# Attention scores of four heads in one product from four masked key copies, with shared memory and half-wise maxima

## The chip, the cores and the metric

One core of a Trainium2 chip runs the whole program. The metric is the device time of one execution in microseconds (us), the median over the timed executions.

## The reference

64 images of 3 x 96 x 96 are cut into 36 patches each, embedded, and passed through one transformer block. A class token makes 37 tokens per image, so there are 2368 tokens of width 256.

```python
x = layernorm(patches, ln1_g, ln1_b)                    # 768 wide
h = concat(cls, layernorm(x @ W + bias, ln2_g, ln2_b) + pos)
# attention, 16 heads of 16, rotary positions on q and k
n = _layernorm(h)
q, k, v = heads(n @ Wqkv + bqkv)
q = q * cos + rotate_half(q) * sin
k = k * cos + rotate_half(k) * sin
h = h + softmax(q @ k.T / 4) @ v @ Wout + bout          # per image, 37 x 37
# feed-forward, 1024 wide: ternary weights, activations rounded to 8 bits per token
h = h + bitlinear(gelu(bitlinear(_layernorm(h), W1, b1)), W2, b2)
```

## The kernel before

The tokens stand in 19 tiles of 128 (the last has 64). The program has three stages, and each engine runs its own list of instructions, written out by hand, with semaphores between them.

**The pixel stage** runs in steps `s`. In one step PE multiplies tile s-1 by the patch weights (`patch_product`, L421), turns the pixels of tile s (L409), makes q or k of a pair of tiles (`qk_product`, L463, L466), the values of a tile (`value_product`, L439), turns the normalised h (L448) and fetches the position rows (`position_rows`, L400). DVE takes statistics, makes h (`h_first`, L728) and rotates q and k (L799, the exchange at L805, L812); POOL makes inverse roots and adds the rotated halves (L1184, L1187). ACT in each step runs, in this order, `h_out` (L1020), `values_out` (L1030), `h_normal` (L1012), in every second step `keys_out` (L1039), and last `pixels_out` (L1006), whose output `patch_product` of the next step needs. `keys_out(j)` copies 256 tokens of rotated keys into the key canvas `qkT`, twice, each time with a mask that leaves every second head. In steps 11 and 13 ACT also sums the absolute values of the feed-forward weights (L1076, L1079), which SP has loaded over used-up pixel tiles.

**The attention stage** works on 22 groups of three images (the last has one). `scores(p)` (L523) is 32 calls of 32 x 64 or 32 x 37 stationary columns and 74 moving columns: a row group of 32 partitions holds two heads of q, and two masked key copies side by side give the scores of two heads. On PE each float32 call is two matmul records, each with a weight load. The scores of a group fill parts of four PSUM banks. `soften(p)` on DVE takes the maxima of all 16 heads (L872) and subtracts them (L876), 128 x 592 elements in one instruction each. ACT takes the exponential (L1098), DVE the sums and reciprocals (L883, L886), POOL multiplies (L1252) and, between, makes the ternary weights. `turn_probs` (L549) is 8 transposes, ACT evacuates them (L1092), and `attend` (L565) is 24 calls, 48 matmul records. PE's order in a step is `scores(s)`, `attend(s-4)`, `turn_probs(s-3)`. `scores(p)` waits for `s_sub` of group p-1. The first groups are interleaved with the end of the pixel stage (steps 26 to 30), on PE, DVE and ACT alike.

**The feed-forward stage** follows over the 19 tiles; the change leaves its instructions as they are.

Much of the attention stage's memory (`pr`, `vb`, `pT` and others) lies over used-up pixel tiles 6 to 17.

Of the kernel before, what the change touches and what calls it, by code (L numbers as in the profile page):

```python
# [13 lines left out]
ALU = mybir.AluOpType  # L14
# [8 lines left out]
D = 256  # L23
# [17 lines left out]
NW = F * D  # L41


def head_order():


    return [4 * r + 2 * c + e for c in range(2) for r in range(4) for e in range(2)]


def shape_constants():  # L50
# [8 lines left out]
    pmask = (row[:, None] // HD) % 2 == np.arange(2)[None, :]  # L59
# [16 lines left out]
FTAB = 128 + NH + 2 + 2 + 2 + TOK + NT + 1 + D  # L76
# [20 lines left out]
def vit_block(nc, a, out):  # L97
    with ExitStack() as ctx:
# [11 lines left out]
        taken_o = pmask_o + 2  # L110
# [3 lines left out]
        w_in = sb("w_in", [128, KP, D])  # L114
# [13 lines left out]
        yoff = sb("yoff", [128, D])  # L128
# [13 lines left out]
        ximg = sb("ximg", [128, NT + 1, PD])  # L142
        h = sb("h", [128, NT + 1, D])
        qkT = sb("qkT", [128, 6, COLS])
        vsc = nc.dram_tensor("vsc", (COLS + 16, VROW), F32, kind="Internal").ap()

        def carve(region, layout):
# [17 lines left out]
        early = qkT[:, :, :].rearrange("p m c -> p (m c)")  # L165
# [5 lines left out]
        pix = ximg[:, :, :].rearrange("p t n -> p (t n)")  # L171
        GPX = 6 * PD
        w1, w2 = carve(pix[:, 0:GPX], [([2, F], F32), ([8, D], F32)])
        *hd, n2T0, n2T1 = carve(pix[:, 0:GPX], 3 * [([F], F32)] + 2 * [([8, 128], BF16)])
        n2T = (n2T0, n2T1)

        later = carve(pix[:, GPX:NT * PD], 2 * [
            ([HC, PW], F32), ([NH], F32), ([NH], F32), ([NH], F32), ([2, 128], BF16), ([D], F32)]
            + 4 * [([NH, 64], F32)] + 3 * [([3, D], F32)])
        pT, mx, tot, rec, nT, ob = zip(later[:6], later[6:12])  # L180
        pr, vb = later[12:16], later[16:19]

# [13 lines left out]
            "orow v_ready v_evac v_blank v_stored0 v_stored1 v_zero p_zero vb0 vb1 vb2 "  # L196
# [22 lines left out]
        xT = two("xT", [128, KP, 128])  # L219
# [4 lines left out]
        ymid = two("ymid", [128, D])  # L224
        hnT = sb("hnT", [128, 2, 128 * HB])
        vt = two("vt", [128, 2, HC, 2, HD])
        hn = two("hn", [128, D])
        qa = two("qa", [128, 2, 256])
        qb = two("qb", [128, 2, 256])
        qs = sb("qs", [128, 2, 256])  # L230
        def rows(t):
            return RL if isinstance(t, int) and t == NT else 128
# [44 lines left out]
        def ps_s(p):  # L277
            return bass.AP(ps, 0, [[4096, score_rows(p)], [512, 4], [TOK, 4], [1, TOK]])

        ps_w = ps[:, 2, D:D + 2]  # L280
# [22 lines left out]
        def _(sp):  # L303
# [33 lines left out]
            def load_values(p):  # L337

                if p < 3:
                    sp.wait_ge(S["v_zero"], p + 1)  # L340
                else:
                    sp.wait_ge(S["o_ready"], p - 2)
                k = images(p)
                for e in range(2):
                    src = bass.AP(vsc.tensor, PW * p * VROW + e * D, [[VROW, 48], [TOK * VROW, k], [1, D]])
                    sp.dma_start(vb[p % 3][64 * e:64 * e + 48, 0:k, :], src).then_inc(S[f"vb{p % 3}"], 16)

            sp.wait_ge(S["y_scaled"], 6)
            sp.dma_start(w1[:], a["W1"].rearrange("(k p) n -> p k n", p=128)).then_inc(S["ld_f1"], 16)
            sp.dma_start(w2[:], a["W2"].rearrange("(k p) n -> p k n", p=128)).then_inc(S["ld_f2"], 16)  # L350
# [4 lines left out]
            for p in range(3):  # L355
                load_values(p)
            store_values(NT)
            sp.wait_ge(S["v_stored0"], 16 * (NT // 2 + 1))
            for p in range(3, NG):
                load_values(p)  # L360
# [11 lines left out]
        def _(pe):  # L372
# [39 lines left out]
            def patch_product(t):  # L412
                pe.wait_ge(S["x_evac"], t + 1)
                war(pe, "y_scaled", t)
                if t == 16:
                    pe.wait_ge(S["w_rc"], 1)
# [53 lines left out]
            def weight_total():  # L470
                pe.wait_ge(S["w_abs"], 2)
                pe.wait_ge(S["y_scaled"], 13)
# [12 lines left out]
            def patch_step(s):  # L485
                if live(s - 1, NT + 1):
                    if s == 15:
                        weight_total()
# [9 lines left out]
                if live(s - 2, NT + 1):  # L498
                    position_rows(s - 2)

# [11 lines left out]
            def scores(p):  # L512
# [3 lines left out]
                war(pe, "s_sub", p, 1)  # L516
                def product(r, c, i, row0, token0, n):

                    a = PW * p
                    rhs = bass.AP(qkT, qkT[32 * r:32 * r + 32, 2 + c, a + TOK * i:a + TOK * i + TOK].offset,  # L520
                                  [[6 * COLS, 32], [2 * COLS, 2], [1, TOK]])
# [857 lines left out]
```

## Time and profile before

| | |
|---|---|
| timed executions | 314.68 and 317.25 us, median 315.96 |
| profiled execution | 311.74 us, its span 309.5 us |
| granted TensorE clock | 0.983 of full speed over the span |
| busy share of the span | PE 88%, DVE 79%, POOL 58%, ACT 54% |

PE is TensorE's matmuls, PEld its weight loads, DVE is VectorE, ACT ScalarE, POOL GpSimd, SP the engine that issues most DMAs. Times in the timeline count from the start of the span.

### The profile page before, as it was taken

Reading aid. Unit: us, or ns where it says so; the run is one execution under the profiler, and the core shown is the slowest. Engines: PE = TensorE matmul, PEld = TensorE weight load, DVE = VectorE, ACT = ScalarE, POOL = GpSimd, SP = SyncE. Lnnn points to the kernel's source line nnn. Section 1 sums busy time; section 2 is a strip of 40 time slices with the busy share of each in tenths; the row PEclk is TensorE's granted clock in tenths of the full one; section 3 lists DMA queues with packets and bytes.
Section 4 is the critical chain, followed back from the end, with each engine's and each line's share of the span. In section 5 each row is a group of like instructions: output and inputs, shape, how many; then the busy total and the mean of one; then the engine's idle time right before and its main releaser. Section 6 shows DMA issues by size and latency. Waiting matters only on the chain.

```text
span 309.5 us, 9583 instructions
## 1 busy us (share of the span) xinstructions
PE 273.9 (88%) x3788; PEld 220.8 (71%) x3796; DVE 244.6 (79%) x616; ACT 168.1 (54%) x270; POOL 180.0 (58%) x314
## 2 busy tenths in 40 slices
PE   8999989999999997997966678779987899999865
PEld 7888777878887875676755566668755688876544
DVE  0978989878878787879766666657779999999981
ACT  0342442464325333444644455455736999999993
POOL 0356865775566564875465557432587877777610
PEclk9999999999999999999799999987999999999999
DMA  6799880100100101123522242222100011110102
GB/s 207 245 314 399 305 277 34 37 36 34 68 36 35 36 34 68 68 104 90 115 71 75 68 118 82 80 80 80 54 3 2 0 35 36 36 36 34 36 34 76
DMA packets 18987, 27.67 MB, mean 89 GB/s; under 512 B 1984, under 2 KB 13184, under 8 KB 18944
## 3 DMA queue, kind: packets, MB, share of 16 engines
q1 hardware_dynamic: 18224, 26.18, 25.9%
q10 hardware_dynamic: 720, 0.90, 1.1%
q8 instruction: 30, 0.49, 0.7%
q14 instruction: 13, 0.11, 0.1%
HBM read 19.76 MB, written 7.31 MB: 87 GB/s over the span
## 4 chain that ended last, share of the span: by engine, by line
PE 38%; DVE 27%; issue 18%; POOL 6%; ACT 6%; DMA 4%; DVEq 0%; SPq 0%; ACTq 0%; POOLq 0%
PE ps L523 7%; PE ps L421 6%; PE ps L549 6%; PE ps L463 6%; DVE ximg L944 4%; POOL rs L1174 4%; PE ps L565 4%; DVE steps_of L921 3%; PE ps L439 3%; DVE ximg L876 2%; DVE ximg L872 2%; DVE st L679 2%; DMA qkT<-in_offsets 2%; DVE st L734 2%; DVE ymid L699 2%
## 5 line engine op out<-in xcount | busy, mean ns | idle before, releaser
L1174 POOL TENSOR_TENSOR rs<-rs,nhalf 128x1 f32<-128x1 f32 (+1 forms) x76 | 50.3, 662 | 51.2 <-DVE rs L745 31.9
L421 PE MATMUL ps<-w_in,xT 128*128 128x256 f32 (+1 forms) x228 | 52.9, 382 | 1.7 <-ACT xT L1006 1.2
L421 PEld LDWEIGHTS ps<-w_in,xT 128*128 128x128 f32 (+1 forms) x228 | 41.2, 187 | 8.8 <-ACT xT L1006 2.3
L1252 POOL TENSOR_TENSOR ximg<-ximg 128x592 f32<-128x592 f32 (+1 forms) x22 | 26.4, 1199 | 36.1 <-DVE ximg L886 36.1
L1012 ACT ACTIVATE hn<-h,nmr,rs 128x256 f32<-128x256 f32 (+1 forms) x19 | 11.4, 600 | 57.9 <-POOL nmr L1201 57.9
L463 PE MATMUL ps<-hnT,w_qk 128*128 128x256 f32 (+1 forms) x160 | 39.0, 373 | 0.6 <-DVE qs L805 0.6
L872 DVE TENSOR_REDUCE ximg<-ps 128x16 f32<-128x592 f32 (+1 forms) x22 | 16.8, 766 | 21.8 <-PE ps L523 21.8
L463 PEld LDWEIGHTS ps<-hnT,w_qk 128*128 128x128 f32 x160 | 26.7, 190 | 5.9 <-issue 1.2
L523 PE MATMUL ps<-qkT 32*37 32x74 f32 (+1 forms) x1360 | 23.2, 248 | 7.4 <-issue 4.3
L523 PEld LDWEIGHTS ps<-qkT 32*64 32x64 f32 (+1 forms) x1360 | 18.4, 129 | 13.3 <-issue 13.3
L549 PE MATMUL ps<-tab,ximg 128*128 128x128 f32 (+1 forms) x176 | 26.0, 294 | 1.9 <-issue 1.9
L1092 ACT ACTIVATE ximg<-ps 128x444 f32<-128x444 f32 (+1 forms) x44 | 21.3, 528 | 10.4 <-PE ps L549 10.3
L944 DVE SCALAR_TENSOR_TENSOR ximg<-ps,steps_of,wide 128x1024 f32<-128x1024 f32 (+1 forms) x19 | 24.2, 1274 | 1.2 <-issue 1.2
L1139 ACT ACTIVATE ximg<-ximg,magic,steps_of 128x1024 f32<-128x1024 f32 (+1 forms) x19 | 23.6, 1240 | 2.1 <-DVE steps_of L935 2.0
L921 DVE TENSOR_REDUCE steps_of<-ximg 128x1 f32<-128x1024 f32 (+1 forms) x19 | 22.9, 1206 | 1.4 <-ACT ximg L1134 1.3
L622 PE MATMUL ps<-tab,ximg 128*128 128x128 f32 (+1 forms) x152 | 19.7, 272 | 4.6 <-ACT ximg L1146 4.6
L565 PE MATMUL ps<-ximg 128*32 128x37 f32 x1024 | 16.0, 203 | 8.6 <-issue 8.1
L549 PEld LDWEIGHTS ps<-tab,ximg 128*128 128x128 f32 (+1 forms) x176 | 20.5, 149 | 3.2 <-issue 2.2
L728 DVE SCALAR_TENSOR_TENSOR h<-ymid,rs,ps 128x256 f32<-128x256 f32 (+1 forms) x19 | 9.1, 480 | 17.3 <-PE ps L400 11.2
L679 DVE BATCH_NORM_STATS2 st<-ximg 128x6 f32<-128x384 f32 (+1 forms) x38 | 19.2, 547 | 4.0 <-DMA ximg<-in_x 4.0
L1084 ACT ACTIVATE qkT<-ps 128x222 f32<-128x222 f32 (+1 forms) x22 | 7.7, 352 | 26.9 <-PE ps L565 26.9
L565 PEld LDWEIGHTS ps<-ximg 128*32 128x32 f32 x1024 | 12.6, 112 | 13.3 <-issue 12.3
(110 smaller groups left out, 652.9 us busy)
## 6 DMA issues: line engine op xcount, KB each, us to landing
ximg<-in_x SPq DMA_DIRECT2D x18, 384.0 KB, 11.5
ximg<-vsc SPq DMA_DIRECT2D x42, 144.0 KB, 2.9
vsc<-vt SPq DMA_DIRECT2D x18, 256.0 KB, 2.0
out<-ximg SPq DMA_DIRECT2D x18, 128.0 KB, 1.7
ximg<-in_W SPq DMA_DIRECT2D x2, 1024.0 KB, 6.3
qkT<-in_W SPq DMA_DIRECT2D x2, 384.0 KB, 4.2
wide<-in_rows SPq DMA_DIRECT2D x1, 640.0 KB, 11.7
qkT<-in_offsets ACTq DMA_DIRECT2D x1, 512.0 KB, 5.2
```

Source lines behind the costliest of these rows:

```text
L421: mm = pe.matmul(dst[0:n, :], xT[t % 2][:, k, 0:n], w_in[:, k, :], start=(k == 0), stop=(k == KP - 1))
L463: pe.matmul(dst[:, m, 0:n], w_qk[:, k, c0:c0 + 128], hn_canvas(2 * j, n)[:, k, :], start=(k == 0), stop=False)
L523: return pe.matmul(dst.rearrange("p (e t) -> p e t", e=2), qkT[32 * r:32 * r + 32, c, a + token0:a + token0 + n], rhs, start=True, stop=True)
L549: mm = pe.transpose(ps[:, b, 128 * g:128 * g + n], flat[0:n, at0:at0 + 128], (in_order if n == 128 else ident)[0:n, 0:n])
L565: mm = pe.matmul(ps_out(p % 2)[32 * c:32 * c + 32, m, TOK * i:TOK * i + TOK], vb[p % 3][:, i, 2 * HD * g:2 * HD * g + 2 * HD], pT[p % 2][: ...
L679: v.bn_stats(st[t % 2][0:n, j, :], ximg[0:n, t, PD // 2 * j:PD // 2 * (j + 1)]).then_inc(S["x_stat"], 1)
L872: v.tensor_reduce(mx[u][0:n, :].rearrange("p (r h) -> p r h", r=4), ps_s(p), AX.X, ALU.max).then_inc(S["s_max"], 1)
L921: v.tensor_reduce(sc[j % 8][0:n, c:c + 1], src[0:n, :], AX.X, ALU.max, apply_absolute_value=True).then_inc(S[f"{x}_amax"], 1)
L944: v.scalar_tensor_tensor(out=hd[t % 3][0:n, :], in0=ps_f[0:n, :], scalar=sc[t % 8][0:n, 6:7], in1=fb1[0:n, :], op0=ALU.mult, op1=ALU.add). ...
L1139: act.activation(hd[t % 3][0:n, :], hd[t % 3][0:n, :], ACT.Identity, bias=magic[0:n, :], scale=sc[(t + 3) % 8][0:n, 5:6]).then_inc(S["f_rn ...
L1174: pool.tensor_tensor(rs[u][0:n, i:i + 1], rs[u][0:n, i:i + 1], nhalf[0:n, :], ALU.pow).then_inc(S[done], 1)
L1252: pool.tensor_tensor(x, x, rec[u][0:n, :].unsqueeze(2).to_broadcast([n, NH, TOK]), ALU.mult).then_inc(S["s_norm"], 1)
```

## The change

**Scores.** `qkT` grows from 6 to 10 slabs of 2368 columns. `keys_out` makes four masked copies, each with one head in four. A row group is now 64 partitions with four heads of q, and one call has four key copies side by side: 16 calls of 64 rows, 64 or 37 stationary and 148 moving columns take the place of 32 calls of 32 rows and 74 moving columns. The heads stand in their natural order.

**Halves.** `s_ready`, `s_max` and `s_sub` count halves of two banks. DVE runs two maxima and two subtractions of 128 x 296 elements; a half of `scores(p)` waits only for the subtraction of the same half of group p-1.

**Memory.** The canvas now covers the first pixel tiles (up to tile 12), and the feed-forward weights lie behind it. `pr` takes the place of the patch weights and the turned pixels, `pT`, `nT` and `ob` that of the turned h and the rotation buffers, and `vb` has two buffers in place of three. So the weights are loaded after `y_scaled` of tile 17 (in SP's list between the stores of value tiles 8 and 9) and no longer after tile 5; their absolute values are summed after ACT's steps 23 and 25, and `weight_total` on PE comes at step 27 between `scores(1)` and `scores(2)`. `load_values(p)` waits for `attend(p-2)`.

```diff
-                for e in range(2):
+                act.wait_ge(S["x_stat"], 2 * ((3 * COLS + at0 + n - 1) // PD) + 2)
+                for e in range(4):
                     ins = act.activation(qkT[:, 2 + 2 * e:4 + 2 * e, at0:at0 + n], qa[1][:, :, 0:n], ACT.Copy,
                                          scale=tab[:, pmask_o + e:pmask_o + e + 1])
...
-                war(pe, "s_sub", p, 1)
...
+                def product(q, i, row0, token0, n):
+
+                    a, c, r0 = PW * p, q // 2, q % 2 * 64
+                    rhs = bass.AP(big, qkT[r0:r0 + 64, 2 + c, a + TOK * i:a + TOK * i + TOK].offset,
+                                  [[CANVAS, 64], [2 * COLS, 4], [1, TOK]])
+                    dst = ps[row0:row0 + n, q, 0:4 * TOK]
+                    return pe.matmul(dst.rearrange("p (j t) -> p j t", j=4),
+                                     qkT[r0:r0 + 64, c, a + token0:a + token0 + n], rhs, start=True, stop=True)
 
                 for c in range(2):
+                    both = (2 * c, 2 * c + 1)
+                    if p:
+                        pe.wait_ge(S["s_sub"], 2 * p - 1 + c)
                     if images(p) == 3:
...
+                        for q in both:
+                            product(q, 1, 0, 0, 64)
+                            product(q, 1, 64, TOK - 10, 64)
+                        for q in both:
+                            product(q, 2, 64, 2 * TOK, TOK)
+                            mm = product(q, 0, 0, 0, TOK)
...
+                    mm.then_inc(S["s_ready"], 1)
...
+                for c in range(2):
+                    v.wait_ge(S["s_ready"], 2 * p + 1 + c)
+                    v.tensor_reduce(quads[:, c], ps_s(p, c), AX.X, ALU.max).then_inc(S["s_max"], 1)
                 war(v, "p_turned5", p, 4)
...
+                for c in range(2):
+                    v.wait_ge(S["s_max"], 2 * p + 1 + c)
+                    v.tensor_tensor(probs[:, c], ps_s(p, c), quads[:, c].unsqueeze(3).to_broadcast([n, 2, 4, TOK]),
+                                    ALU.subtract).then_inc(S["s_sub"], 1)
...
-                if s == 11:
+                if s == NT + 5:
                     act.wait_ge(S["ld_f1"], 16)
                     act.activation(w1t[:, :, :], w1[:, :, :], ACT.Abs, accum_out=wabs[:, 0:1]).then_inc(S["w_abs"], 1)
-                if s == 13:
+                if s == NT + 7:
...
+                if t == 8:
+                    sp.wait_ge(S["y_scaled"], NT)
+                    sp.dma_start(w1[:], a["W1"].rearrange("(k p) n -> p k n", p=128)).then_inc(S["ld_f1"], 16)
+                    sp.dma_start(w2[:], a["W2"].rearrange("(k p) n -> p k n", p=128)).then_inc(S["ld_f2"], 16)
```

## Rows read from the trace of the kernel before

**Rows 1.** The page: engines' busy time with recorded instructions, and one DMA queue.

```profile
PE 273.9 (88%) x3788; PEld 220.8 (71%) x3796; DVE 244.6 (79%) x616; ACT 168.1 (54%) x270; POOL 180.0 (58%) x314
...
q8 instruction: 30, 0.49, 0.7%
```

**Rows 2.** Busy time by engine in three stretches: pixel stage, its end, groups 5 to 20.

```profile
55.88:108.90 53.02, 52.24 (x284) 43.72 (x282) 43.42 (x138) 23.42 (x45) 33.91 (x56) 1.00 0.11 41
...
119.73:138.10 18.37, 15.90 (x136) 12.08 (x136) 13.93 (x29) 8.59 (x19) 12.96 (x18) 1.00 0.21 80
...
153.70:214.87 61.17, 46.00 (x1922) 38.12 (x1922) 39.43 (x65) 31.46 (x66) 30.61 (x27) 0.94 0.29 82
```

**Rows 3.** PE's timeline in the pixel stage: start, duration, instruction, [idle before it].

```profile
89.00 2.75 PE L421 MATMUL ps<-w_in,xT 128*128 128x256 f32 x12
...
95.86 2.86 PE L421 MATMUL ps<-w_in,xT 128*128 128x256 f32 x12 [0.30 <-ACT xT L1006]
...
102.36 2.75 PE L421 MATMUL ps<-w_in,xT 128*128 128x256 f32 x12
```

**Rows 4.** ACT's timeline in the pixel stage, and its sum over the first weight.

```profile
61.37 1.90 ACT L1076 ACTIVATE w1t<-ximg 128x2048 bf16<-128x2048 f32 x1
...
93.28 0.60 ACT L1012 ACTIVATE hn<-h,nmr,rs 128x256 f32<-128x256 f32 x1 [3.54 <-POOL nmr L1201]
93.79 1.32 ACT L1039 ACTIVATE qkT<-qa,tab 128x512 f32<-128x512 f32 x2
95.02 0.79 ACT L1006 ACTIVATE xT<-ps 128x768 f32<-128x768 f32 x1
```

**Rows 5.** DVE's timeline at the end of the pixel stage.

```profile
127.83 0.69 DVE L799 TENSOR_TENSOR qa<-ps,tab 128x512 f32<-128x512 f32 x1 [0.92 <-ACT qkT L1039]
```

**Rows 6.** PE's timeline in the attention stage.

```profile
156.29 0.53 PE L565 MATMUL ps<-ximg 128*32 128x37 f32 x35 [1.36 <-issue]
...
168.45 0.36 PE L565 MATMUL ps<-ximg 128*32 128x37 f32 x17 [1.49 <-issue]
...
169.77 0.94 PE L523 MATMUL ps<-qkT 32*64 32x74 f32 x64
170.72 0.53 PE L565 MATMUL ps<-ximg 128*32 128x37 f32 x37
172.41 0.33 PE L565 MATMUL ps<-ximg 128*32 128x37 f32 x11 [1.15 <-issue]
172.67 1.09 PE L549 MATMUL ps<-tab,ximg 128*128 128x128 f32 x8
173.69 0.94 PE L523 MATMUL ps<-qkT 32*64 32x74 f32 x64
```

**Rows 7.** PE's timeline where `attend` runs without a gap.

```profile
196.85 0.65 PE L565 MATMUL ps<-ximg 128*32 128x37 f32 x48
197.42 1.10 PE L549 MATMUL ps<-tab,ximg 128*128 128x128 f32 x8
```

**Rows 8.** PE's timeline late in the attention stage.

```profile
207.03 1.00 PE L523 MATMUL ps<-qkT 32*64 32x74 f32 x34
...
209.83 1.97 PE L549 MATMUL ps<-tab,ximg 128*128 128x128 f32 x8
211.73 1.30 PE L523 MATMUL ps<-qkT 32*64 32x74 f32 x64
```

**Rows 9.** DVE's timeline of one group.

```profile
170.76 0.78 DVE L872 TENSOR_REDUCE ximg<-ps 128x16 f32<-128x592 f32 x1 [1.68 <-PE ps L523]
171.57 0.78 DVE L876 TENSOR_TENSOR ximg<-ps,ximg 128x592 f32<-128x592 f32 x1
172.26 0.76 DVE L883 TENSOR_REDUCE ximg<-ximg 128x16 f32<-128x592 f32 x1
```

**Rows 10.** Groups of DVE instructions by shape: busy us, mean ns of one | idle before.

```profile
L921 DVE TENSOR_REDUCE steps_of<-ximg 128x1 f32<-128x1024 f32 x18 | 21.7, 1206 | 0.9 <-ACT ximg L1134 0.8
...
L921 DVE TENSOR_REDUCE steps_of<-hn 128x1 f32<-128x256 f32 x18 | 7.0, 390 | 1.1 <-POOL hn L1293 1.1
```

More of the change, by code:

```diff
@@ L41 @@
 NW = F * D
+CANVAS = 6 * COLS + (NT + 1) * PD
 def head_order():
-    return [4 * r + 2 * c + e for c in range(2) for r in range(4) for e in range(2)]
+    return list(range(NH))
 def shape_constants():
@@ L127, in vit_block @@
         g1s = sb("g1s", [128, KP])
-        yoff = sb("yoff", [128, D])
+        back = sb("back", [128, 3 * D])
+        yoff = back[:, 0:D]
         hot = sb("hot", [K3, COLS], BF16)
@@ L217, in two @@
             return [sb(f"{name}{u}", shape, dt) for u in range(2)]
-        xT = two("xT", [128, KP, 128])
+        xT = [front[:, KP * (D + 128 * u):KP * (D + 128 * (u + 1))].rearrange("p (k c) -> p k c", c=128) for u in range(2)]
         st = two("st", [128, 4, 6])
@@ L223, in vit_block @@
         nmr = two("nmr", [128, 2])
-        ymid = two("ymid", [128, D])
-        hnT = sb("hnT", [128, 2, 128 * HB])
+        ymid = [back[:, D * (1 + u):D * (2 + u)] for u in range(2)]
+        turned = sb("turned", [128, 2 * 128 * HB])
+        hnT = turned[:, :].rearrange("p (k c) -> p k c", k=2)
         vt = two("vt", [128, 2, HC, 2, HD])
         hn = two("hn", [128, D])
-        qa = two("qa", [128, 2, 256])
-        qb = two("qb", [128, 2, 256])
+        spun = sb("spun", [128, 4 * 512])
+        qa, qb = ([spun[:, 512 * (v + u):512 * (v + u + 1)].rearrange("p (m c) -> p m c", m=2) for u in range(2)]
+                  for v in (0, 2))
         qs = sb("qs", [128, 2, 256])
+        pr = carve(front[:, :], 3 * [([NH, 64], F32)]) + [pr3]
+        vb = [sb("vb0", [128, 3, D]), back[:, :].rearrange("p (i d) -> p i d", i=3)]
+        mx, tot, rec = (two(name, [128, NH]) for name in ("mx", "tot", "rec"))
+        pT0, = carve(turned[:, :], [([HC, PW], F32)])
+        pT1, nT0, nT1, ob0, ob1 = carve(spun[:, :], [([HC, PW], F32)] + 2 * [([2, 128], BF16)] + 2 * [([D], F32)])
+        pT, nT, ob = (pT0, pT1), (nT0, nT1), (ob0, ob1)
         def rows(t):
@@ L358, in _ @@
             sp.wait_ge(S["v_stored0"], 16 * (NT // 2 + 1))
-            for p in range(3, NG):
+            for p in range(2, NG):
                 load_values(p)
@@ L499, in patch_step @@
                     position_rows(s - 2)
+                if s == NT + LAG:
+                    weight_total()
             pe.wait_ge(S["cset"], 1)
@@ L537, in scores @@
-                mm.then_inc(S["s_ready"], 1)
+                        for q in both:
[4 more added lines that the diff above has]
+                            mm = product(q, 0, 0, 0, TOK)
+                    else:
+                        for q in both:
+                            mm = product(q, 0, 0, 0, TOK)
+                    mm.then_inc(S["s_ready"], 1)
@@ L1261, in _ @@
             ins.then_inc(S["p_zero"], 1)
-            for u in range(3):
-                patch_step(NT + 5 + u)
-                pool.memset(vb[u][:, :, :], 0.0).then_inc(S["v_zero"], 1)
+            patch_step(NT + 5)
+            pool.memset(vb[0][:, :, :], 0.0).then_inc(S["v_zero"], 1)
+            patch_step(NT + 6)
+            pool.wait_ge(S["h_ready"], NT + 1)
+            pool.memset(vb[1][:, :, :], 0.0).then_inc(S["v_zero"], 1)
+            patch_step(NT + 7)
             patch_step(NT + 8)
```

89 lines of the change are left out of this document (31 added, 58 removed).

## The prediction, made before the changed kernel ran

> **What bounds the kernel now.** I read the busy shares first, then busy time by stretch, then the timelines of PE and ACT where the change reaches them. The shares [rows 1] only say that PE leads. The stretches [rows 2] say more. In the pixel stage PE is busy 52.24 of 53.02 us: whatever makes PE wait there is paid in full. In groups 5 to 20 (16 group periods, 61.17 us, so 3.82 us a group) PE is busy 46.00, DVE 39.43, ACT 31.46, POOL 30.61: nobody is full, and the timeline has to say what holds the pace.
>
> In that timeline [rows 6] the reader is to see a hole inside `attend`, a run of independent matmuls: 37 matmuls, 1.15 us of nothing ("issue", no semaphore), then the other 11. The holes end at 156.29, 160.40, 164.16, 168.45 and 172.41, on average 4.03 us apart (three of the five stand in [rows 6]). And they wander: in the group before it the hole has 31 matmuls ahead of it and 17 behind, here 37 and 11, 6 further on. A group has 120 matmuls, so the hole comes every 126 matmuls, or 252 recorded instructions with their weight loads. The page has a queue that moves "instruction" packets: 30 of them, against 3788 + 3796 recorded PE instructions, which is 253 each [rows 1]. I read the two together: PE's instructions arrive in blocks, and a block costs 4.03 us from one arrival to the next however fast PE gets through it. The bound now is a count of instructions: 240 recorded ones a group give 240/252 x 4.03 = 3.84 us, against 3.82 measured.
>
> The Trainium skill ("Runtime: NRT & Kernel Launch", Instruction fetch mechanics) has blocks of 256 instructions, fetched by the sequencer's own queue while it executes the block before, and calls the cost of a boundary mostly hidden. The trace agrees on the block and not on the cost: 1.15 to 1.49 us per boundary stand open. If the rule held here, the holes would be something else and would stay; that is the last rival below.
>
> **The change part by part.**
>
> *Scores, instructions.* 64 matmuls and 64 loads a group become 32 and 32. A group then has 176 recorded instructions, and the block limit falls to 176/252 x 4.03 = 2.81 us.
>
> *Scores, columns.* Today a group of PE without holes is scores to attend 0.95 us (169.77 to 170.72), attend to turn 0.57 us [rows 7], turn to scores 1.02 us (172.67 to 173.69) [rows 6]: 2.54 us. No matmul of 64 rows and 148 columns stands in this trace. The nearest row for moving columns is the patch product, 12 matmuls of 256 columns in 2.75 us, 229 ns each, 0.895 ns a column [rows 3]; so 74 columns take 66 ns and 148 take 132. Today 64 matmuls over 8 tiles of the array would stream for 8 x 66 = 0.53 us, and take 0.95: the tiles do run side by side, with 0.42 us of issue and tail. The new form has 4 tiles: 32 matmuls over 4 are 8 x 132 = 1.06 us. Half of the issue cost goes, so I take 1.30 us, 0.35 more than today. Ends: 0.70 us if issue alone counts (half the instructions), 2.3 us if only two of the four tiles run at once (16 x 132 plus tail). I take 1.30 because the present form is at 8-fold overlap and differs in nothing but tile height. PE's own group is then 2.89 us.
>
> *What is left of the holes.* Block time 4.03 against own time of 252 instructions, which depends on what falls into the block: one whole group (2.89) plus 76 instructions more. If those are of `attend` it is 2.89 + 0.46 = 3.35, a hole of 0.7; with `turn_probs` and scores in it, 4.6 to 4.9, no hole. Walking twelve blocks through a group in steps of 76 gives holes of 0.67, 0.48, 0.12, 0.12, 0.68 and 0.37 in six of them, 0.20 a block, 0.14 a group. So a group takes 3.03 us. Ends: 2.81 and, by the columns' upper end, 3.9.
>
> *Halves on DVE.* The two reduces over 256 and 1024 elements [rows 10] give 390 and 1206 ns, 1.06 ns an element and 118 ns fixed, so a half of 296 is 0.43 us; two are 0.87 against 0.78. I use the same for the subtraction: at most +0.2 us a group. Independent instructions even overlap (the reduce at 172.26 starts before the subtraction from 171.57 is over [rows 9]). DVE needs 39.43/16 = 2.46 us a group today, 2.7 at most afterwards, under 3.03: hidden. If PE came to 2.6 it would cost up to 0.1. The wait on halves queues PE's `attend` and `turn_probs` behind `scores`, but the half it waits for was subtracted while PE turned the probabilities: nothing.
>
> *POOL, ACT, values.* POOL is busy 1.9 us a group and ACT 2.0 [rows 2], hidden under 3.03. Two value buffers leave about two groups less one `attend`, 5.4 us, for a load that lands in 2.9 us (the page's DMA issues) after some 0.8 us of issue: hidden, up to 0.3 a group if not.
>
> *Attention, sum.* 16 x 3.03 = 48.5 against 61.2: -12.7 us. Ends: 16 x 2.81 is -16.2; 16 x 3.9 is +1.2.
>
> *Key copies in the pixel stage.* In each second step ACT runs `h_normal` (from 93.28, released by POOL), two copies (1.32 us) and then `pixels_out` to 95.81 [rows 4]; PE's patch product starts at 95.86 after 0.30 us of waiting for it [rows 3]. The step with copies takes 6.86 us on PE (89.00 to 95.86), the one without 6.50 [rows 3]. Two more copies put 1.33 us straight between `h_normal` and `pixels_out`, and the slack is already used up. It isn't won back: `position_rows` ends PE's step, `h_first` on DVE follows it, and `h_normal` follows that. This holds for steps 12, 14, 16 and 18: 4 x 1.33 less 0.1 of slack at the last, +5.2 us. Ends: +1.3 if it is a shift paid once, +5.4.
>
> *Sums over the weights.* 1.90 us each on ACT [rows 4], today in steps 11 and 13, where PE doesn't wait for them: nothing won. They move to the end of the pixel stage, along with the copies. From 119.73 to 138.10 ACT is busy 8.59 us of 18.37, 9.8 idle [rows 2]. Into it go four times two copies (5.3) and two sums with their read-outs (4.2), 9.5 us: the idle time is gone, and behind ACT stand the values' evacuation (PE's value product waits for it), DVE's next rotation, which already waited 0.92 us for the copies once [rows 5], and the first exponentials. Following copies, rotation, sum on POOL and copies again from pair to pair, with 2.65 us in place of 1.32, I get the rotation of pair 7 some 3 us late, the first maxima 2.5 us, and group 5's scores +2.7 us. Ends +1 and +5. The weights' loads put 2 MB ahead of the store of value tile 9; loads like these took 5.0 and 7.5 us to land (the queue's issues at 37.8 and 38.2), and `values_out(11)` asks for that store some 11 us later: hidden by about 2 us. `weight_total` and the scales are 0.3 us each, inside the 2.7.
>
> **Sum** against the profiled execution: +5.2 + 2.7 - 12.7 = -4.8 us, 311.74 to 306.9. That execution is 4.2 us under the median of the timed ones (315.96, from 314.68 to 317.25), so the forecast for the median is 315.96 - 4.8 = 311.2 us. What stays the same: the feed-forward stage. 2% either way (309.6 and 322.3) is about what a measurement of this kernel can tell from no change.
>
> **The rivals.**
>
> 1. *The blocks give more, the copies cost less.* If scores don't lengthen and the pixel stage only shifts: attention -14.5 (2.92 us a group), pixel stage +2, its end +1.5: -11, 305. For it: the 6.50 us steps lie 0.1 over the 6.4 us of PE's own work, so there is little to absorb; against it: the wait of 0.30 in the very step with copies.
>
> 2. *Slower: half the overlap of tiles.* If only two of four tiles stream at once, scores take 2.3 us, PE's own group 3.95, longer than a block: 16 x 3.95 = 63.2, +2.0, with +7.9 makes +9.9, 326. It decides from 3.33 us a group on, where attention no longer pays for the 7.9. For it: 4 tiles give the queue fewer independent places. Against it: today's 0.95 us for 64 matmuls.
>
> 3. *The clock falls for longer.* At the lower of the two levels (1.2 in place of 2.4 GHz) the 8 transposes took 1.97 us in place of 1.09, scores 1.30 in place of 0.94 [rows 6, 8], and the group there 4.70 us [rows 8]. It fell twice in this stage, around 148 and 206 us. A later and emptier start of attention could add a long stretch: 30 us at +1 us a group is +9, about 320. Against it: between 155 and 203 us, with PE busy three quarters, it stayed up, and PE will be fuller.
>
> 4. *The holes stay.* If they come with the group and not with the count, a group is 2.89 + 1.28 = 4.17 us, +5.6, total +13.5, 329. Against it: the wandering by 6 matmuls and the 30 packets.
>
> **How the numbers follow.** Forecast (own range 307 to 315) 0.52, rival 1 0.20, rival 2 0.10, rival 3 0.13, rival 4 0.05. Faster by over 2%: a third of the forecast's and nearly all of rival 1, 0.35. Slower by over 2%: rivals 2 and 4 and a third of rival 3, 0.18. The rest, 0.47, within 2%. The range of 8 in 10 leaves out rivals 2 and 4 and the lower part of rival 1: 304 to 321.
>
> **What the changed profile would show.** Scores with 32 matmul records in some 1.3 us; some 25 instruction packets (22 groups x 64 fewer instructions, 1360 in all, are 5 blocks); starts of scores 3.0 us apart, with holes in half of the groups at most; patch steps with copies of 8.2 us beside 6.5; group 5's scores at 153.7 + 7.9 = 161.6. It would be wrong if the hole's distance weren't 4.03 us any more, if scores took 2 us or more, or if PE's wait for ACT in the even steps stayed at 0.3.

## The result and the profile after

The changed kernel took **303.8 us** (median of 11 executions, 303.29 to 307.24), the kernel before 316.79 us (10 executions, 314.63 to 318.38). The ratio is **0.962, with an interval of 0.958 to 0.966**: 12 us faster (13.0 between the medians), where 4.8 were forecast. (A ratio leaves disturbed executions out, so it can lie up to 0.7% beside the quotient of the medians.) The profiled execution took 303.35 us, with a span of 301.5, against 311.74 and 309.5: from profile to profile the gain is only 8.4 us. The difference between 8.4 and 12 is a point of its own below.

First the page: busy time and instructions, and the queue of instruction packets, against [rows 1].

```profile
PE 274.7 (91%) x3108; PEld 221.6 (73%) x3116; DVE 247.1 (82%) x660; ACT 179.1 (59%) x290; POOL 179.0 (59%) x313
...
q8 instruction: 25, 0.41, 0.6%
```

PE's busy time is the same as before (274.7 against 273.9 us) with 680 fewer instructions, in 5 packets fewer, as forecast. So nothing was won in PE's work; what shrank is the time in which PE did nothing.

Then the stretches, cut where PE starts the same work as in [rows 2]: pixel stage, its end up to the scores of group 5, groups 5 to 20. Columns: stretch, its length, then busy time and instructions of PE, PEld, DVE, ACT and POOL, granted clock, DMA share, GB/s.

```profile
56.40:114.36 57.96, 52.20 (x283) 43.45 (x281) 44.56 (x138) 25.14 (x49) 34.17 (x56) 1.00 0.10 37
...
114.36:160.12 45.76, 41.50 (x384) 31.89 (x384) 36.36 (x98) 27.60 (x54) 24.85 (x32) 0.96 0.36 115
...
160.12:207.10 46.98, 45.37 (x1410) 37.69 (x1409) 41.80 (x97) 30.87 (x65) 31.38 (x28) 1.00 0.36 105
```

The middle one of the kernel before, which [rows 2] show only in part, was:

```profile
108.90:153.70 44.80, 39.99 (x543) 30.72 (x543) 37.23 (x87) 17.96 (x38) 26.65 (x34) 0.96 0.26 78
```

| stretch | before | after | difference | forecast |
|---|---|---|---|---|
| before the pixel stage | 55.88 | 56.40 | +0.5 | 0 |
| pixel stage | 53.02 | 57.96 | +4.9 | +5.2 |
| its end | 44.80 | 45.76 | +1.0 | +2.7 |
| groups 5 to 20 | 61.17 | 46.98 | -14.2 | -12.7 |
| the rest | 94.6 | 94.4 | -0.2 | 0 |

**The pixel stage, PE.** Starts of the patch product, as in [rows 3].

```profile
91.96 2.75 PE L428 MATMUL ps<-front 128*128 128x256 f32 x12
...
100.04 2.86 PE L428 MATMUL ps<-front 128*128 128x256 f32 x12 [1.52 <-ACT front L1018]
...
106.54 2.75 PE L428 MATMUL ps<-front 128*128 128x256 f32 x12
```

The step with key copies takes 8.08 us, the one without 6.50. ACT in the same step, as in [rows 4]:

```profile
96.24 0.60 ACT L1024 ACTIVATE hn<-h,nmr,rs 128x256 f32<-128x256 f32 x1 [3.54 <-POOL nmr L1216]
96.75 2.54 ACT L1052 ACTIVATE big<-spun,tab 128x512 f32<-128x512 f32 x4
99.20 0.78 ACT L1018 ACTIVATE front<-ps 128x768 f32<-128x768 f32 x1
```

ACT idles 3.54 us *ahead* of `h_normal`, and then does the copies *behind* it, where `pixels_out` and with it PE wait. The reader is to keep this idle time in mind: the last experiment uses it.

**The attention stage, PE.** One group, and a group with a hole, as in [rows 6].

```profile
165.66 1.24 PE L529 MATMUL ps<-big 64*64 64x148 f32 x32
166.84 0.65 PE L575 MATMUL ps<-spun,back 128*32 128x37 f32 x48
167.41 1.09 PE L559 MATMUL ps<-tab,front 128*128 128x128 f32 x8
168.44 1.24 PE L529 MATMUL ps<-big 64*64 64x148 f32 x32
...
178.06 0.65 PE L575 MATMUL ps<-spun,back 128*32 128x37 f32 x48
180.19 1.03 PE L559 MATMUL ps<-tab,front 128*128 128x128 f32 x8 [1.49 <-issue]
```

Scores to `attend` take 1.18 us, 0.23 more than before; a group 2.78 us (165.66 to 168.44). Holes have become rare: this is the only one of the stretch that the trace marks as "issue", and 1.6 us of the stretch are not PE's (46.98 less 45.37), against 15.2 before.

### The profile page after: what moved, and what is told of

The parts are those of the page before. It is cut to its first block, busy times and chain, and to the rows that moved or that the text cites. A ratio compares the mean times of both kernels' runs of the same rounds, so it can differ in the third digit from the quotient of the medians.

```text
span 301.5 us, 8296 instructions
## 1 busy us (share of the span) xinstructions
PE 274.7 (91%) x3108; PEld 221.6 (73%) x3116; DVE 247.1 (82%) x660; ACT 179.1 (59%) x290; POOL 179.0 (59%) x313
## 4 chain that ended last, share of the span: by engine, by line
PE 41%; DVE 25%; issue 13%; ACT 10%; POOL 5%; DMA 5%; DVEq 0%; SPq 0%; ACTq 0%
PE ps L428 10%; PE ps L529 6%; PE ps L470 6%; PE ps L559 6%; ACT big L1052 5%; DVE big L956 4%; PE ps L575 3%; DVE steps_of L933 3%; PE ps L446 3%; POOL rs L1189 2%; PE ps L418 2%; DMA big<-in_offsets 2%; DVE st L689 2%; DVE spun L967 2%; DMA big<-in_W 2%
## 5 line engine op out<-in xcount | busy, mean ns | idle before, releaser
L428 PE MATMUL ps<-front 128*128 128x256 f32 (+1 forms) x228 | 52.9, 382 | 6.7 <-ACT front L1018 6.2
L428 PEld LDWEIGHTS ps<-front 128*128 128x128 f32 (+1 forms) x228 | 41.1, 187 | 14.0 <-ACT front L1018 7.6
L470 PE MATMUL ps<-turned,w_qk 128*128 128x256 f32 (+1 forms) x160 | 39.5, 377 | 0.0
L470 PEld LDWEIGHTS ps<-turned,w_qk 128*128 128x128 f32 x160 | 27.3, 194 | 5.6 <-issue 1.1
L529 PE MATMUL ps<-big 64*64 64x148 f32 (+1 forms) x680 | 27.4, 291 | 2.0 <-DVE front L889 1.6
L1052 ACT ACTIVATE big<-spun,tab 128x512 f32<-128x512 f32 (+1 forms) x40 | 24.2, 676 | 1.7 <-POOL spun L1202 1.6
L956 DVE SCALAR_TENSOR_TENSOR big<-ps,steps_of,wide 128x1024 f32<-128x1024 f32 (+1 forms) x19 | 24.2, 1276 | 0.7 <-issue 0.7
L1154 ACT ACTIVATE big<-big,magic,steps_of 128x1024 f32<-128x1024 f32 (+1 forms) x19 | 23.5, 1239 | 2.1 <-DVE steps_of L947 2.0
L933 DVE TENSOR_REDUCE steps_of<-big 128x1 f32<-128x1024 f32 (+1 forms) x19 | 22.9, 1207 | 1.8 <-ACT big L1149 1.8
L446 PE MATMUL ps<-w_v,turned 128*128 128x256 f32 (+1 forms) x76 | 20.6, 394 | 2.4 <-ACT vt L1042 2.4
```

The costliest lines, as they stand in the source:

```text
L428: mm = pe.matmul(dst[0:n, :], xT[t % 2][:, k, 0:n], w_in[:, k, :], start=(k == 0), stop=(k == KP - 1))
L446: mm = pe.matmul(ps_v[0:n, :], hn_canvas(t, n)[:, k, :], w_v[:, k, :], start=(k == 0), stop=(k == 1))
L470: pe.matmul(dst[:, m, 0:n], w_qk[:, k, c0:c0 + 128], hn_canvas(2 * j, n)[:, k, :], start=(k == 0), stop=False)
L529: return pe.matmul(dst.rearrange("p (j t) -> p j t", j=4), qkT[r0:r0 + 64, c, a + token0:a + token0 + n], rhs, start=True, stop=True)
L933: v.tensor_reduce(sc[j % 8][0:n, c:c + 1], src[0:n, :], AX.X, ALU.max, apply_absolute_value=True).then_inc(S[f"{x}_amax"], 1)
L956: v.scalar_tensor_tensor(out=hd[t % 3][0:n, :], in0=ps_f[0:n, :], scalar=sc[t % 8][0:n, 6:7], in1=fb1[0:n, :], op0=ALU.mult, op1=ALU.add). ...
```

## The experiments

Medians in us; each ratio is against the kernel before, timed alongside. Runs 1 to 4, 5 to 8 and 9 to 11 were timed together, on three chips, and run 12 on a fourth. The clock is TensorE's granted one, least and greatest of the executions; the last column is what PE did not fill of groups 5 to 20 in the profile. The runs "wide scores only", "wide scores and halves", "two copies" and "half of `attend`" leave out part of the work, so their output is not the reference's; they serve to price a part.

| kernel | median | ratio (95%) | clock | PE empty |
|---|---|---|---|---|
| before again | 313.66 | 0.999 (0.995 to 1.004) | 0.967 to 0.994 | 15.9 |
| wide scores only | 301.14 | 0.960 (0.956 to 0.964) | 0.999 to 1.0 | 3.1 |
| wide scores and halves | 297.01 | 0.947 (0.942 to 0.951) | 0.994 to 1.0 | 0.7 |
| changed, short products added | 321.25 | 1.025 (1.020 to 1.029) | 0.994 to 0.995 | 0.0 |
| changed again | 303.09 | 0.960 (0.957 to 0.963) | 0.994 to 0.999 | |
| changed, two copies | 297.15 | 0.940 (0.936 to 0.944) | 0.994 to 1.0 | 0.9 |
| changed, copies last | 300.40 | 0.952 (0.948 to 0.955) | 0.989 to 0.994 | 2.2 |
| before, half of `attend` | 307.92 | 0.975 (0.970 to 0.979) | 0.972 to 0.989 | 10.2 in 13 groups |
| before, long products added | 314.33 | 1.009 (1.005 to 1.014) | 0.984 to 1.0 | 4.8 |
| changed, two copies on POOL | 305.05 | 0.980 (0.974 to 0.985) | 0.982 to 1.0 | 1.6 |
| changed, two on POOL, two last | 303.61 | 0.974 (0.968 to 0.980) | 0.982 to 0.989 | |
| changed, copies first | 296.37 | 0.948 (0.942 to 0.954) | 0.994 to 1.0 | 0.4 |

**1. The kernel before, again.** No edit.

> The kernel before, unchanged, to see why its timed executions (median 316.79 us) lie 5 us above the one that was profiled (311.74) while those of the changed kernel do not (303.8 against 303.35). Theory A: the granted TensorE clock falls for longer in the timed ones; then each execution's time goes with its granted clock, from 0.983 at 311.7 us down to about 0.96 at 317. Theory B: the blocks of PE instructions arrive more slowly in some executions; then the clock stays near 0.98 at 317 us and a profile of a slow execution shows more than 4.03 us from hole to hole.

Its 12 executions spread from 310.35 to 315.55 us, at clocks from 0.967 to 0.994. Over the 29 executions of the two equal kernels timed here, time and granted clock go together (correlation -0.81): 1.5 us for 0.01 of clock. Beside the later runs the same fit over the kernel before gives 0.7, 1.1 and 2.1 us, so the size is rough. In a second profile, groups 5 to 20 take 59.66 us in place of 61.17:

```profile
153.38:213.04 59.66, 43.72 (x1921) 36.10 (x1921) 39.18 (x65) 31.18 (x66) 30.54 (x27) 1.00 0.30 84
```

The clock did not fall at 206 us this time, and 3.73 us a group is what the blocks alone cost here: the holes stand 3.93 us apart on average, from 3.58 to 4.37. (In the first profile it is 3.99 over all 14 holes, and the 4.03 of the prediction is the mean of its first four distances.) So the time of the kernel before isn't one number, and the clock goes with it, as theory A had it. Which of the two leads is not shown: no execution at a low clock was profiled, and blocks that arrive later would lengthen the holes and could bring the clock down with them.

**2. Wide scores only.** The kernel before, with 16 wide calls whose four key slabs are those of the two copies as they stand, no halves, no new memory plan.

```diff
-                        for r in range(4):
-                            product(r, c, 1, 0, 0, 64)
+                        for q in both:
+                            product(q, 1, 0, 0, 64)
...
+                    rhs = bass.AP(qkT, qkT[r0:r0 + 64, 2, ...].offset, [[6 * COLS, 64], [COLS, 4], [1, TOK]])
```

> The kernel before with its 32 score calls of 32 rows and 74 columns replaced by 16 of 64 rows and 148 columns. Two key copies, the old memory, maxima and subtraction in one piece. The four key slabs that a call reads are the two masked copies of both halves, so the scores are not those of the reference; shapes and counts are those of the change. Block theory: 176 recorded PE instructions a group, so the attention stage gets back most of its 14.2 us; but scores of a group and its maxima and subtraction now follow one another (1.2 + 0.1 + 1.6 + 0.2 = 3.1 us), so about 3.1 us a group, -11 us against the kernel before; pixel stage as before. Rival (the halves carry the gain): a group of 3.6 us or more, -3 us or less.

Groups 5 to 20 take 49.19 us. First PE, then DVE in one group:

```profile
163.08 1.24 PE L523 MATMUL ps<-qkT 64*64 64x148 f32 x32 [0.20 <-DVE ximg L877]
164.26 0.65 PE L566 MATMUL ps<-ximg 128*32 128x37 f32 x48
164.84 1.09 PE L550 MATMUL ps<-tab,ximg 128*128 128x128 f32 x8
166.13 1.24 PE L523 MATMUL ps<-qkT 64*64 64x148 f32 x32 [0.20 <-DVE ximg L877]
```

```profile
164.40 0.78 DVE L873 TENSOR_REDUCE ximg<-ps 128x16 f32<-128x592 f32 x1 [0.50 <-PE ps L523]
165.21 0.78 DVE L877 TENSOR_TENSOR ximg<-ps,ximg 128x592 f32<-128x592 f32 x1
```

A group is now 3.05 us, a closed ring that [rows 6] could not show because the holes covered it: scores (163.08 to 164.40), maxima (to 165.21), subtraction, and the next scores wait for it at 166.13. The halves exist to open this ring. The trace of before does show the wait further on, in groups where the hole comes inside the scores:

```profile
198.69 0.49 PE L523 MATMUL ps<-qkT 32*64 32x74 f32 x22 [0.17 <-DVE ximg L876]
```

**3. Wide scores and halves.** The same with two maxima and two subtractions, each half of scores waiting for its own.

```diff
+                    if p:
+                        pe.wait_ge(S["s_sub"], 2 * p - 1 + c)
```

> As wide_only, and maxima and subtraction in two halves of two banks each, as in the change. Everything but the two further key copies and the new memory. Block theory with halves: 2.94 us a group as in the changed kernel, the pixel stage and its end as in the kernel before, so the changed kernel less what the copies cost (4.9 + 1.0): 6 us under the changed kernel, about 298. Rival (copies cost nothing in the end, a shift): within 1.5 us of the changed kernel.

The same stretch again:

```profile
153.25:199.33 46.08, 45.36 (x1409) 37.83 (x1408) 41.39 (x96) 30.80 (x65) 30.72 (x28) 1.00 0.39 107
```

The stretch of groups 5 to 20 goes from 49.19 to 46.08: the halves are worth 3.1 us here, PE is busy 98%. The median of this kernel is 6 us under that of run 5, as expected, and its span 7.7 us under that of the changed kernel: so much is lost through the two further copies and the new memory plan together.

**4. Short products added to the changed kernel**, to bring the instruction count back.

```diff
+                    if p > 3:
+                        for _ in range(16):
+                            pe.matmul(ps[0:32, 2 * c, 256:258], hot[:, 0:32], pos_rows[:, 0:2], ...)
```

> The changed kernel with 32 tiny bfloat16 matmuls more in each group from group 4 on (111 rows, 32 stationary and 2 moving columns, into unused columns of the score banks): 64 more recorded PE instructions, 240 a group as in the kernel before, for little work. Block theory: groups 5 to 21 go back to 240/252 x 4.03 = 3.84 us, +14 us in all, with holes of 1 us or more marked issue, one in every 126 matmuls. Rival (the holes belong to the 32-row form of the scores, or to waits): only the tiny matmuls' own time is added, some 0.5 us a group, +8 us, and holes stay as rare as in the changed kernel.

PE's timeline, then groups 5 to 20:

```profile
176.59 0.55 PE L538 MATMUL ps<-pos_rows,hot 111*32 111x2 bf16 x16
177.07 0.74 PE L529 MATMUL ps<-big 64*64 64x148 f32 x16
```

```profile
161.47:223.86 62.39, 62.39 (x1924) 50.91 (x1921) 41.72 (x97) 30.86 (x65) 30.54 (x27) 1.00 0.29 80
```

I had sized them wrongly: 16 of two columns took 0.48 us, so PE's own group came to 3.90 us, over the 3.84 of the block. No hole is left where holes of 1 us were expected, and PE's own work explains the time as well as the count does. The run doesn't tell the two apart; run 8 does.

**5. The changed kernel, again.** No edit.

> The changed kernel once more, so that the parts below stand on the same chip beside it. Theory A of the clock (it falls less in the changed kernel, since PE has no long holes): granted clock 0.988 to 1.0 in all executions, a spread of some 4 us against 8 us for the kernel before, and a ratio near 0.965. Rival: the spread and the ratio were one chip's; ratio 0.975 or more.

Six executions within 1.5 us (302.5 to 303.98) at 0.994 to 0.999, while the kernel before alongside ran at 0.966 to 0.978 and took 314.44 to 317.65.

**6. Two copies.** `keys_out` writes e = 0 and 1 only.

```diff
-                for e in range(4):
+                for e in range(2):
```

> The changed kernel with two key copies in place of four; the last two of the four slabs hold what was there before, so half of the scores are not those of the reference. Memory and counts as in the change. Theory (copies paid in full between h_normal and pixels_out): steps with copies go back from 8.1 to 6.86 us, 4 x 1.25 = 5 us, and the end of the pixel stage wins 0.5 to 1 more: 5.5 to 6 us under the changed kernel. Rival (a shift paid once): 1 to 2 us under it.

The pixel stage:

```profile
55.84:108.90 53.06, 52.16 (x283) 43.42 (x281) 43.45 (x136) 19.91 (x41) 33.81 (x56) 1.00 0.11 41
```

The pixel stage is back at 53.06 us, its end falls from 45.76 to 43.58, attention is unchanged at 46.82. The two copies cost 5.9 us of the median and 7.7 of the span. The new memory plan costs nothing measurable: this kernel stands at 293.8 us of span, as does run 3, which has the old plan and its copies at the old cost.

**7. Copies last.** `keys_out` behind `pixels_out`.

> The changed kernel with one line moved: in each of ACT's steps the four key copies come behind pixels_out and no longer ahead of it. The output is the reference's. Theory: PE no longer waits for pixels_out in the steps with copies; all pixel steps are 6.4 to 6.5 us, 4 x 1.6 = 6.5 us less, and the copies have until the rotation two steps later; 6 us under the changed kernel, 0.945 to 0.95 of the kernel before. Rival: the wait moves to the next step's h_out and values_out, for which PE's value product and the turn of h wait; then 2 us or less are won.

ACT, then PE, behind the pixel stage:

```profile
120.99 2.54 ACT L1052 ACTIVATE big<-spun,tab 128x512 f32<-128x512 f32 x4
```

```profile
124.21 1.16 PE L446 MATMUL ps<-w_v,turned 128*128 128x256 f32 x4 [3.28 <-ACT vt L1042]
```

The pixel stage wins 4.6 us (53.35), and the end gives 1.2 back (46.92): there the copies stand ahead of the evacuation of the values, and PE waits 3.28 us. Groups 5 to 20 take 0.9 us more (47.91), and no row here says why. Against the changed kernel of run 5 2.7 us are left, where 6 were expected: nearer to the rival.

**8. Half of `attend` left out of the kernel before**, in groups 4 to 17.

```diff
-                for m in range(2):
+                for m in range(2 if p < 4 or p > NG - 5 else 1):
```

> The kernel before with half of attend's calls left out in groups 4 to 17 (the second half of the heads isn't attended there), scores unchanged in the 32-row form: 48 fewer recorded PE instructions a group, 192 in place of 240. Block theory: 192/252 x 4.03 = 3.07 us a group, so the holes shrink or vanish and 14 groups win 0.7 us each, -8 to -10 us, though only 0.3 us of PE's own time a group is taken away. Rival (the holes belong to the 32-row form of the scores): holes of 1.2 us a group stay and at most 0.3 us a group is won, -4 us.

PE's timeline:

```profile
172.13 0.66 PE L523 MATMUL ps<-qkT 32*37 32x74 f32 x36 [0.49 <-issue]
172.73 0.41 PE L565 MATMUL ps<-ximg 128*32 128x37 f32 x24
173.07 1.09 PE L549 MATMUL ps<-tab,ximg 128*128 128x128 f32 x8
174.57 0.89 PE L523 MATMUL ps<-qkT 32*64 32x74 f32 x58 [0.40 <-DVE ximg L876]
176.50 0.33 PE L523 MATMUL ps<-qkT 32*37 32x74 f32 x6 [1.04 <-issue]
```

From one hole to the next PE runs 36 + 24 + 8 + 58 = 126 matmuls, as in [rows 6]. A group now has 96 matmuls, and the holes wander by 30 a group in place of 6. So they come by count, whatever the work is; only their distance varies, from 3.72 to 5.87 us a block here. A group takes 3.35 us (13 in 43.58), 0.38 to 0.47 under the full one (3.73 and 3.82); my figure of 3.07 was too low, since the ring of run 2 (waits of 0.40 on the subtraction), a hole of 2.50 us and the half-clock stretch behind it come in. The median is 7.8 us under the kernel before, just short of the 8 to 10 of the block theory; the rival allowed 4.

**9. Long products added to the kernel before**, 8 of 256 bf16 columns a group.

```diff
+                    if p > 3 and c == 0:
+                        for _ in range(8):
+                            pe.matmul(ps[:, 0, 256:512], hot[:, 0:128], pos_rows[:, 0:256], ...)
```

> The kernel before with 8 long bfloat16 matmuls (111 rows, 128 stationary and 256 moving columns) ahead of the scores of each group from group 4 on: 16 more recorded PE instructions a group and some 0.9 us more of PE's own time. Block theory: own time is then 3.5 us, the block limit 256/252 x 4.03 = 4.1 us a group, so the padding goes mostly into the holes: +0.3 us a group, +5 us in the profile, although 16 us of work are added. Clock theory (the holes are what lets the granted clock fall, and the falls make the timed executions slower than the profiled one): granted clock up from 0.967-0.994 to 0.99 or more in all executions, so that the timed median rises by 1 to 3 us only. Rival for both (PE's time simply adds): +12 us or more.

PE's timeline of one group:

```profile
174.35 1.03 PE L529 MATMUL ps<-pos_rows,hot 111*128 111x256 bf16 x8 [0.20 <-DVE ximg L879]
175.32 0.99 PE L523 MATMUL ps<-qkT 32*64 32x74 f32 x64
176.24 0.65 PE L568 MATMUL ps<-ximg 128*32 128x37 f32 x48
176.81 1.09 PE L552 MATMUL ps<-tab,ximg 128*128 128x128 f32 x8
178.12 1.03 PE L529 MATMUL ps<-pos_rows,hot 111*128 111x256 bf16 x8 [0.21 <-DVE ximg L879]
```

Some 17 us of work (18 groups by 0.97) added to PE cost 2.8 us by the ratio, 1.1 by the medians: it fell into the holes. And the clock: 0.984 to 1.0, mean 0.995, against 0.962 to 1.0, mean 0.982, for the kernel before alongside; three of the 12 executions stay under the 0.99 that was expected for all. That is the nearest thing here to a test of the clock alone: same kernel, holes filled with work that serves nothing, higher clock.

The rows also limit the block figure. Four groups in a row, from 170.59 to 185.68 us, take 3.77 us each with 128 matmuls, so 126 take 3.71 us, and no hole is marked between them. The expected 4.1 us a group did not come; it is 3.93 over the stretch. So 4.03 us is no floor for one block: some blocks come faster.

**10 and 11. Two of the four copies on POOL**, with the order of the changed kernel, and with copies last.

```diff
+            def more_keys(j):
+                pool.wait_ge(S["qk_sum"], j + 1)
...
+                    ins = pool.tensor_scalar(qkT[:, 2 + 2 * e:4 + 2 * e, at0:at0 + n], qa[1][:, :, 0:n],
+                                             tab[:, pmask_o + e:pmask_o + e + 1], None, ALU.mult)
```

> The changed kernel with the third and fourth key copy on POOL, at the end of its step, and only two on ACT. The output is the reference's. Theory: as with two copies only, 6 us under the changed kernel (0.94 of the kernel before), since POOL is busy 34 of 58 us in the pixel stage and the copies cost it some 1.2 us in each second step. Rival: POOL's inverse roots, which h_normal waits for, come later; then 3 us or less are won.

> As pool_copies, and the two copies left on ACT come behind pixels_out. The output is the reference's. Theory: the 0.36 us in each of four steps that two copies still cost go as well, 1.5 us under pool_copies. Rival: as in copies_last, part of it comes back behind the copies in the next step; no difference from pool_copies.

Run 10: POOL's timeline, then the end of the pixel stage:

```profile
90.78 3.11 POOL L1215 TENSOR_SCALAR big<-spun,tab 128x512 f32<-128x512 f32 x2
```

```profile
111.27:163.26 51.99, 44.61 (x385) 33.85 (x385) 38.32 (x99) 21.43 (x42) 43.02 (x45) 0.90 0.31 101
```

Both missed: a copy on POOL takes 1.56 us, against 0.63 on ACT, and at the end of the pixel stage the others wait for POOL (busy 43.02 of 51.99 us): DVE 4.7 us for its copies, ACT 6.3 us for its sums (1.6 in the changed kernel). There PE is empty for 7.4 us, against 4.3 in the changed kernel, and the clock is at 0.90 of full speed. Each is slower than its counterpart on ACT alone, runs 5 and 7.

**12. Copies first.** `keys_out` ahead of `h_normal`, into ACT's idle time.

```diff
+                if live(s - LAG - 2, NT + 2) and (s - LAG) % 2:
+                    keys_out((s - LAG - 2) // 2)
                 if live(s - 3, NT + 1):
                     h_normal(s - 3)
-                if live(s - LAG - 2, NT + 2) and (s - LAG) % 2:
-                    keys_out((s - LAG - 2) // 2)
```

> The changed kernel with one step of ACT's order moved: the four key copies come ahead of h_normal in their step, where ACT stood idle for 3.5 us waiting for POOL, and no longer behind it. The output is the reference's. Theory: the sum that the copies read is there 4 us earlier, so they fit into the idle time (2.54 us) and neither h_normal nor pixels_out comes later; all pixel steps are 6.4 to 6.5 us, 6.6 us under the changed kernel at the end of the pixel stage, and the end of the stage doesn't lose it, as the values are evacuated ahead of the copies: 0.937 to 0.942 of the kernel before. Rival (part of it comes back at the end of the pixel stage, as with the copies last): 0.95.

ACT's timeline, then the stretches:

```profile
101.03 2.56 ACT L1052 ACTIVATE big<-spun,tab 128x512 f32<-128x512 f32 x4
104.75 0.60 ACT L1024 ACTIVATE hn<-h,nmr,rs 128x256 f32<-128x256 f32 x1 [1.16 <-POOL nmr L1216]
```

```profile
55.61:106.94 51.33, 51.33 (x282) 43.44 (x280) 43.48 (x136) 25.09 (x49) 33.75 (x56) 1.00 0.11 42
...
152.27:198.41 46.14, 45.74 (x1410) 37.79 (x1409) 41.95 (x97) 30.93 (x65) 31.43 (x28) 1.00 0.37 107
```

All four copies fit into the idle time ahead of `h_normal`, and 1.16 us of it remain. PE is busy in all of the pixel stage's 51.33 us, every step takes 6.40 us, and even the wait of 0.30 us in [rows 3] is gone. The kernel has the full change, took 296.37 us (294.67 to 296.68) against 314.83 for the one before alongside, and beats both kernels. The ratio of 0.948 lies above the 0.937 to 0.942 expected and near the rival's 0.95, but the rival's mechanism did not come: the pixel stage is 6.6 us shorter than in the changed kernel, as expected, and its end 0.4 (45.33). The span is 8.7 us under that of the changed kernel, where two copies less gave 7.7. The other parts of the 8.7 are 0.8 in groups 5 to 20 and 0.8 ahead of the pixel stage, where the two kernels are alike.

## Why the prediction missed

**Instruction blocks: right.** Packets 25, holes by count in [rows 6] and in run 8, 2.94 us a group against a forecast of 3.03. That the time above PE's own work is 0.17 us a group beside 0.14 is in part luck: the walk had holes of 0.7 us at most, and the trace has one of 1.49 and otherwise slower rows. Two readings were narrow. The "1.15 to 1.49 us per boundary" leaves out the hole of 0.97 at 164.16 and the later ones, down to 0.18; and 4.03 us is a mean, around which single blocks lie from 3.58 to 4.46. The trace did not bear out the rule of the Trainium skill ("Runtime: NRT & Kernel Launch", Instruction fetch mechanics) that boundaries are mostly hidden, where PE's own work for 252 instructions is short: at 2.67 us (2.54 a group) they stood open. With 3.71 us (run 9) and above they were hidden for the most part.

**Scores: too dear.** The tile rows of the changed profile give 1.18 us to the next instruction where I took 1.30. I had estimated half of the issue cost saved. With `attend` 0.57 and turn 1.03, PE's own group is 2.78 us in place of 2.89; over 16 groups that is 1.8 us, and accounts for the -14.2 in place of -12.7. A part of the -14.2 isn't from the change at all: against run 1's profile of before (59.66) it is 12.7. In the first profile the clock fell at 206 us, and it did not in run 1. But that fall is the smaller part of the 1.5 us between the two. Up to the same instruction, with both at full clock, they are already 0.9 us apart, through the distances of their blocks; behind it 0.6 us are left for the clock. (First row: the profile of before; second: that of run 1.)

```profile
153.70:204.36 50.66, 35.89 (x1590) 29.69 (x1589) 32.78 (x54) 26.45 (x55) 28.10 (x25) 1.00 0.31 86
...
153.38:203.17 49.79, 35.95 (x1589) 29.71 (x1589) 32.53 (x54) 26.43 (x55) 27.48 (x25) 1.00 0.32 86
```

**Halves: right on DVE's cost, wrong on their place.** I costed them at nothing and gave them no gain. Run 2 shows what they are for: without them the ring is 3.05 us a group, with them 2.88.

**Copies in the pixel stage: right.** +4.9 against +5.2, steps 8.08 and 6.50, and run 6 takes it back.

**End of the pixel stage: mis-sized.** The step "Sums over the weights" put 2.7 us there, and it was 1.0. DVE's two rotations did wait for the copies, 2.14 and 2.05 us:

```profile
134.94 0.69 DVE L809 TENSOR_TENSOR spun<-ps,tab 128x512 f32<-128x512 f32 x1 [2.14 <-ACT big L1052]
...
141.07 0.69 DVE L809 TENSOR_TENSOR spun<-ps,tab 128x512 f32<-128x512 f32 x1 [2.05 <-ACT big L1052]
```

I had added up delays along ACT's list, and they came nearly so. Counted from the start of the stretch (108.90 and 114.36), the rotation of pair 7 was 2.8 us late (3 forecast), the first maxima 2.0 (2.5 forecast), the scores of group 3 2.0. Then 1.0 us was given back up to group 5: there the kernel before ran at the lower clock and the changed one did not. The first two rows are of before, the third is the same `turn_probs` of the changed kernel:

```profile
148.50 1.97 PE L549 MATMUL ps<-tab,ximg 128*128 128x128 f32 x8
150.40 1.25 PE L523 MATMUL ps<-qkT 32*64 32x74 f32 x64
...
156.03 1.09 PE L559 MATMUL ps<-tab,front 128*128 128x128 f32 x8
```

So of the 1.7 us too much, 0.6 to 1.0 is where the clock happened to fall: run 3, which has the old copies and full clock throughout, takes 44.16 us for this stretch, 0.6 under the kernel before. The rest is in the delays, and what took it up is not separated.

**The step that failed is "Sum".** It took a difference of two profiled executions and subtracted it unchanged from the median of the timed ones: "the forecast for the median is 315.96 - 4.8". The forecast missed by 7.4 us (311.2 against 303.8). Of these, 3.6 us are in the terms (306.9 against 303.35 for the profiled execution): the end of the pixel stage and the attention stage, as above. The other 3.8 us are in this step: the profiled execution of before lay 4.2 us under the median that the forecast started from, and that of the changed kernel only 0.45 us under its own.

With the gap goes the clock. The clock of the timed executions of before behind the 316.79 is not on record, but it varies: 0.962 to 1.0 beside the later runs, 0.966 to 0.978 beside run 5, where its median was 315.76. At the same clock of 0.994, before takes 311.1 us (run 1's profiled execution) and the changed kernel 303.4 (its own): 7.7 us. So I put the 12 us at some 8 us of schedule and some 4 us that go with the clock. This is an estimate across chips: by the 1.5 us per 0.01 of run 1, the 0.020 between the mean clocks of the two kernels in run 5 make 3 us. Rival 3 had the clock in it, but only as a loss from an emptier start.

What I missed is that the holes, 14 in a row of 0.2 to 1.5 us, go with a lower clock, and that filling them may give that back: among the variants that leave PE empty for 5 us or less of groups 5 to 20 (all but the two with copies on POOL) no execution is below 0.984, while the kernel before goes down to 0.962 and, with half of `attend` left out and the holes kept, to 0.972. That the holes cause it is supported by run 9 alone, and within one kernel only by the correlation of run 1; what the chip reacts to stays open, and so does whether the lower clock or a later arrival of blocks costs the time. The pair on POOL, down to 0.982, has its lower clock elsewhere, in the end of the pixel stage (0.90 there in run 10's profile).

**Rivals.** Rival 1 was nearest in number (305), and near in attention (2.92 us a group, 2.94 measured) and in the end of the pixel stage (+1.5, +1.0 measured). But scores did lengthen, by 0.23 us, the copies cost 4.9 us where it had 2, and its 11 us were meant for the profile, where 8.4 came: that it lands near 303.8 is luck. Rivals 2 and 4 fell: 32 matmuls of scores took 1.24 us, and the holes did not stay with the group. The range, 304 to 321, missed by 0.2 us, for its lower end had only profile arithmetic in it and no gap between profile and median.

## What to carry to other kernels

Where PE runs many small matmuls, count its recorded instructions against the interval between the holes; where PE is done with them sooner, fewer and larger instructions win what no shorter instruction does. When an engine has to take on more work, first look for its longest idle time in the step and put the work ahead of what ends it: here the order of two calls in ACT's list was worth some 7 us of the median (296.37 against 303.09 and 303.80, measured apart) and 7.9 of the span from the pixel stage on. And before adding a profiled difference to a median, compare each kernel's profiled execution with its own median, and set both kernels at the same granted clock.

## What the runs showed of the hardware

- PE's recorded instructions come in blocks of 252, on average 3.99 and 3.93 us apart in the two profiles of before, with 3.58 to 4.46 between single ones. With 2.67 us of PE's own work in a block, holes of 0.2 to 1.6 us stood open; with 3.71 us (run 9) few did, and with a group of 120 matmuls at 3.90 us (run 4) none.
- Over 29 executions of one kernel the granted clock ranges from 0.962 to 1.0, and the time goes with it, 1.5 us per 0.01 (run 1). Within the profile, scores of 1.24 us took 2.25 (run 11, at 153.49) where the clock is at the lower level.
- A copy of 128x512 elements scaled by a column of a table takes 1.56 us on POOL and 0.63 us on ACT.
- 16 matmuls of two bf16 columns take 0.48 us, 30 ns each (run 4).
